# The router's products and the feed-forward's first weights moved into the last join

**Profile.** One profiled execution on the slowest core, in us unless ns is written; L12 is line 12 of the kernel. 1 busy time (PEld: TensorE's weight loads), 2 busy tenths in 40 slices (PEclk: granted clock), 3 DMA queues, 4 the chain that ended last, 5 costly groups with the idle time before them and its releaser, 6 DMA issues. The chain is left out here.

```text
span 3329.7 us, 42400 instructions; the slowest of 8 cores (3266.2 to 3329.7 us)
## 1 busy us (share of the span) xinstructions
PE 2650.2 (80%) x13472; PEld 1119.1 (34%) x13472; DVE 1199.1 (36%) x1923; ACT 1406.3 (42%) x2011; POOL 774.6 (23%) x762
## 2 busy tenths in 40 slices
PE   4999986898886443796997999993277664999998
PEld 2433322432222121343443444441133232344343
DVE  2444435655543231121221222124799862012012
ACT  2688883588885120121221222122675542221221
POOL 1000000233330015353553555430035400000000
PEclk9999998999998666898998999997589986999999
DMA  7498788597788994749257225365523344711011
GB/s 153 78 113 104 100 102 217 173 121 101 99 102 155 213 111 126 206 117 238 39 138 217 39 36 138 81 181 162 173 38 54 67 164 105 154 51 41 16 45 45
DMA packets 104612, 384.13 MB, mean 115 GB/s; under 512 B 47166, under 2 KB 47806, under 8 KB 90816
## 3 DMA queue, kind: packets, MB, share of 16 engines
q0 software_dynamic: 70528, 264.91, 44.7%
q1 hardware_dynamic: 33872, 116.50, 11.6%
HBM read 955.45 MB, written 151.18 MB: 332 GB/s over the span
## 5 line engine op out<-in xcount | busy, mean ns | idle before, releaser
L1509 DVE TENSOR_TENSOR M_gb<-M_sil,M_ps 128x512 bf16<-128x512 f32 x156 | 107.1, 687 | 727.0 <-PE M_ptg L1451 700.9
L1440 PE MATMUL M_ps<-B_wsx,M_xT 128*128 128x512 bf16 x1280 | 297.6, 386 | 35.7 <-DMA B_wsx<-z_w,R_widx 27.3
L1482 ACT ACTIVATE M_gT<-M_ptg 128x512 bf16<-128x512 bf16 x156 | 93.1, 597 | 548.1 <-PE M_pso L1465 493.4
L390 ACT ACTIVATE A_E<-A_S 128x1024 bf16<-128x1024 f32 (+1 forms) x320 | 275.3, 897 | 45.3 <-PE A_S L344 41.5
L390 ACT ACTIVATE B_E<-B_S 128x1024 bf16<-128x1024 f32 (+1 forms) x320 | 272.8, 898 | 50.3 <-PE B_S L344 47.4
L1440 PE MATMUL M_ps<-B_wsy,M_xT 128*128 128x512 bf16 x1216 | 275.3, 379 | 0.4
L1758 PE MATMUL D_psi<-D_U,D_wi 128*128 128x512 bf16 x1024 | 245.1, 382 | 22.3 <-DMA D_wi<-d_wiT 22.3
L1774 PE MATMUL D_pso<-D_wo,D_inter 128*128 128x512 bf16 x1024 | 221.7, 379 | 0.4 <-DMA D_wo<-d_woT 0.4
L1476 ACT ACTIVATE M_sil<-M_ps 128x512 f32<-128x512 f32 x156 | 93.1, 597 | 244.2 <-PE M_ps L1440 214.2
L1440 PEld LDWEIGHTS M_ps<-B_wsx,M_xT 128*128 128x128 bf16 x1280 | 125.8, 99 | 197.8 <-issue 57.0
L377 PE MATMUL B_O<-B_E,B_vaug 128*128 128x512 bf16 (+3 forms) x640 | 167.4, 351 | 7.0 <-DVE B_E L425 6.0
(11 more groups left out here) (300 smaller groups left out, 4208.4 us busy)
## 6 DMA issues: line engine op xcount, KB each, us to landing
z_w<-b_w POOLq DMA_DIRECT2D x24, 2048.0 KB, 22.5
z_w<-b_w POOLq DMA_DIRECT2D x24, 1024.0 KB, 14.7
xm<-J_x SPq DMA_DIRECT2D x48, 512.0 KB, 3.6
J_x<-xm SPq DMA_DIRECT2D x32, 512.0 KB, 5.5
H_x<-xin SPq DMA_DIRECT2D x16, 512.0 KB, 3.6
J_x<-xin SPq DMA_DIRECT2D x16, 512.0 KB, 6.6
z_r<-J_ru SPq DMA_DIRECT2D x16, 512.0 KB, 5.6
W_r<-z_r SPq DMA_DIRECT2D x16, 512.0 KB, 12.3
```

Source lines behind the costliest of these rows:

```text
L390: s.activation(out=E[n % RING][:].rearrange("p (h c) -> p h c", h=2)[:, :, c0:CH], in_=S[n % 2][:].rearrange("p (h c) -> p h c", h=2)[:, : ...
L1440: mm = t.matmul(ps[s % 2][:], xT[:, dt * 128:(dt + 1) * 128], ws[p][:, o:o + CH], start=(dt == 0), stop=(dt == NDT - 1))
L1482: s.activation(out=gT[:], in_=ptg[:, 0:CH], func=AF.Identity).then_inc(gt_out.h, 1)
L1509: v.tensor_tensor(out=gb[:], in0=sil[:], in1=ps3[s % 2][:], op=ALU.mult).then_inc(g_done.h, 1)
```

**Old kernel.**

| | before |
|---|---|
| time, median of 3 runs | 3342.94 us (3342.71 to 3343.95) |
| the profiled execution: its time, and the span of its slowest core | 3331.29 us, 3329.7 us |
| spans of the 8 cores | 3266.2 to 3329.7 us |
| TensorE (PE) busy, of the span | 80% |
| VectorE (DVE) busy | 36% |
| ScalarE (ACT) busy | 42% |
| GpSimd (POOL) busy | 23% |
| mean granted clock of TensorE, slowest core | 0.911 |

**Task.**

```python
def _L1_ffn_ref(hidden_states, gate_W, gate_b, wi_W, wi_b, wo_W, wo_b, lora_A, lora_B):
    x = hidden_states
    logits = jnp.einsum('bsd,ed->bse', x, gate_W) + gate_b
    top1 = jnp.argmax(jax.nn.softmax(logits, axis=-1), axis=-1)
    base = jnp.einsum('bsd,fd->bsf', x, wi_W) + wi_b
    out = jnp.zeros_like(x)
    for i in range(lora_A.shape[0]):
        lora = jnp.einsum('bsr,fr->bsf', jnp.einsum('bsd,rd->bsr', x, lora_A[i]), lora_B[i])
        inter = jax.nn.relu(base + lora)
        expert_out = jnp.einsum('bsf,df->bsd', inter, wo_W) + wo_b
        mask = (top1 == i).astype(x.dtype)[..., None]
        out = out + mask * expert_out
    return out
...
# x: 8 x 2048 x 1024; hidden width F = 4096, 8 experts of rank 4
x = x + _layernorm(attention(_layernorm(x)))
x = x + _layernorm(mixture_of_experts(_layernorm(x)))
x = x + _layernorm(_L1_attn_ref(_layernorm(x), ...))
x = x + _layernorm(_L1_ffn_ref(_layernorm(x), ...))
```

**Patch.**

- The last join also computes the logits and the low-rank values, tile by tile, two iterations after the tile was turned over (the loop of TensorE is two iterations longer), in two further PSUM banks. At its end VectorE adds the gate's bias into `D_L` and copies the low-rank values to SBUF (`D_xs`).
- The four 2 MB loads of `D_wi` and the load of the low-rank weights are issued in the join; the four wait for the output products of the second, fifth, eighth and eleventh tile. The loads of `D_wo` stay in the feed-forward.
- `stage_router` is gone. The choice of the expert, its mask and the turning of the result are the first part of the feed-forward. TensorE first does the 8 matmuls of three hidden blocks, then the 16 transposes in two halves through one PSUM bank, then the three low-rank matmuls; from there on it goes on as before.
- `D_psi` has three banks instead of four.

```diff
@@ -807,7 +807,27 @@
             K.end(q, NU)
 
 
-def stage_join(K, tag, xin, xnew, dst, src, wo, w_ready):
+R4 = 32
+NGL = NEXP + R4
+
+
+class Gate:
+
+
+    def __init__(self, K, es, es_r):
+        self.xam = K.sb(es, "D_xam", [128, T], BF16, high=True)
+        self.wi = K.sb(es, "D_wi", [128, FD4 // 128 * 1024], BF16, high=True)
+        self.bt = K.sb(es, "D_bt", [128, FD4 // 4], BF16, high=True)
+        self.gb, self.pri, self.L, self.eq, self.one = [
+            K.sb(es_r, n, [128, NTT * NEXP], F32, high=True) for n in ("D_gb", "D_pri", "D_L", "D_eq", "D_one")]
+        self.m1, self.key = [K.sb(es_r, n, [128, NTT], F32, high=True) for n in ("D_m1", "D_key")]
+        self.xs = K.sb(es_r, "D_xs", [128, NTT * R4], F32, high=True)
+        self.xa = K.sb(es_r, "D_xa", [128, NTT * R4], BF16, high=True)
+        self.xa4 = K.sb(es_r, "D_xa4", [128, NTT * 128], BF16, high=True)
+        self.wi_ld, self.bt_ld = [K.gsig(f"wi_ld{i}") for i in range(4)], K.gsig("bt_ld")
+
+
+def stage_join(K, tag, xin, xnew, dst, src, wo, w_ready, W, pri_h, Gt):
...
+        gw = K.sb(es, "D_gw", [128, NDT * NGL], BF16)
+        psl = K.ps(es, "D_psl", [128, NTT * NEXP])
+        psx = K.ps(es, "D_psx", [128, NTT * R4])
+        gw_ld, c_ld, lg_done = K.gsig("gw_ld"), K.sig("c_ld", 16), K.sig("lg")
...
+            @blk.gpsimd
+            def _(g):
+                g.dma_start(out=gw[:], in_=W["gateAT"]).then_inc(gw_ld.h, 16)
+                g.dma_start(out=Gt.bt[:], in_=W["BT4"]).then_inc(Gt.bt_ld.h, 16)
+                for f in range(4):
+                    g.wait_ge(*y_mm(3 * f + 2))
+                    g.dma_start(out=Gt.wi[:, f * 8192:(f + 1) * 8192], in_=W["wiT"][:, f * 8192:(f + 1) * 8192]
+                                ).then_inc(Gt.wi_ld[f].h, 16)
+
             @blk.sync
             def _(y):
                 for i in range(NX):
                     y.dma_start(out=xr[i][:], in_=xin[i * 128:(i + 1) * 128, :]).then_inc(x_ld[i].h, 16)
+                y.dma_start(out=Gt.gb[:], in_=W["gate_b"]).then_inc(c_ld.h, 16)
+                y.dma_start(out=Gt.pri[:], in_=pri_h).then_inc(c_ld.h, 16)
...
-                for k in range(NTT + 3):
+                for k in range(NTT + 5):
...
-                    if i >= 0:
+                    if 0 <= i < NTT:
                         t.wait_ge(*u_done(i + 1))
                         if i >= 2:
                             t.wait_ge(*out_done(i - 1))
                         turn_tile(t, K, ptr[i % 2], hb[i % 2], tr_done)
+                    i = k - 5
+                    if i >= 0:
+                        if i == 0:
+                            t.wait_ge(*gw_ld(1))
+                        t.wait_ge(*out_done(i + 1))
+                        for dt in range(NDT):
+                            u = dst[:, dt * T + i * 128:dt * T + (i + 1) * 128]
+                            t.matmul(psl[:, i * NEXP:(i + 1) * NEXP], u, gw[:, dt * NGL:dt * NGL + NEXP],
+                                     start=(dt == 0), stop=(dt == NDT - 1))
+                            mm = t.matmul(psx[:, i * R4:(i + 1) * R4], u, gw[:, dt * NGL + NEXP:(dt + 1) * NGL],
+                                          start=(dt == 0), stop=(dt == NDT - 1))
+                        mm.then_inc(lg_done.h, 1)
...
+                v.wait_ge(*c_ld(2))
+                v.wait_ge(*lg_done(NTT))
+                v.tensor_tensor(out=Gt.L[:], in0=psl[:], in1=Gt.gb[:], op=ALU.add)
+                v.tensor_copy(out=Gt.xs[:], in_=psx[:])
...
-def stage_router(K, U, W, pri_h, xam):
...
-            @blk.tensor
-            def _(t):
-                t.wait_ge(*gw_ld(1))
-                for i in range(NTT):
-                    for dt in range(NDT):
-                        u = U[:, dt * T + i * 128:dt * T + (i + 1) * 128]
-                        t.matmul(psl[:, i * NEXP:(i + 1) * NEXP], u, gw[:, dt * NC_:dt * NC_ + NEXP],
-                                 start=(dt == 0), stop=(dt == NDT - 1))
-                        mm = t.matmul(psx[:, i * R4:(i + 1) * R4], u, gw[:, dt * NC_ + NEXP:(dt + 1) * NC_],
-                                      start=(dt == 0), stop=(dt == NDT - 1))
-                mm.then_inc(mm_done.h, 1)
-                for q in range(4):
-                    t.wait_ge(*rep_done(4))
-                    if q >= 2:
-                        t.wait_ge(*out_done(q - 1))
-                    for j in range(4):
-                        i = q * 4 + j
-                        tr = t.transpose(ptr[q % 2][:, j * 128:(j + 1) * 128], xa4[:, i * 128:(i + 1) * 128],
-                                         K.identb[:])
-                    tr.then_inc(tr_done.h, 1)
-
-            @blk.vector
-            def _(v):
-                v.wait_ge(*c_ld(2))
-                v.wait_ge(*mm_done(1))
-                v.tensor_tensor(out=L[:], in0=psl[:], in1=gb[:], op=ALU.add).then_inc(step.h, 1)
-                first_max(v, L, m1, eq, key, pri, one, step(1), step, 1)
-                v.wait_ge(*step(6))
-                mask = one[:].rearrange("p (t e o) -> p t e o", e=NEXP, o=1).broadcast_to((128, NTT, NEXP, 4))
-                v.tensor_tensor(out=xa[:].rearrange("p (t e r) -> p t e r", e=NEXP, r=4),
-                                in0=psx[:].rearrange("p (t e r) -> p t e r", e=NEXP, r=4), in1=mask,
-                                op=ALU.mult).then_inc(step.h, 1)
-                v.wait_ge(*step(7))
-                for q in range(4):
-                    v.tensor_copy(out=xa4[:].rearrange("p (t c) -> p t c", c=128)[:, :, q * R4:(q + 1) * R4],
-                                  in_=xa[:].rearrange("p (t c) -> p t c", c=R4)).then_inc(rep_done.h, 1)
-
-            @blk.scalar
-            def _(s):
-                for q in range(4):
-                    s.wait_ge(*tr_done(q + 1))
-                    s.activation(out=xam[:, q * 512:(q + 1) * 512], in_=ptr[q % 2][:],
-                                 func=AF.Identity).then_inc(out_done.h, 1)
...
+NPSI = 3
+
+
+def stage_ffn(K, U, Gt, W, xin, xout):
...
-        psi = [K.ps(es, f"D_psi{i}", [128, CH]) for i in range(4)]
+        psi = [K.ps(es, f"D_psi{i}", [128, CH]) for i in range(NPSI)]
+        ptr = K.ps(es, "D_rtr", [128, D], BF16)
         pso = [K.ps(es, f"D_pso{i}", [128, D]) for i in range(2)]
...
-                g.dma_start(out=bt[:], in_=W["BT4"]).then_inc(bt_ld.h, 16)
-                for f in range(4):
-                    g.dma_start(out=wi[:, f * 8192:(f + 1) * 8192], in_=W["wiT"][:, f * 8192:(f + 1) * 8192]
-                                ).then_inc(wi_ld[f].h, 16)
                 for f in range(4):
                     g.dma_start(out=wo[:, f * 8192:(f + 1) * 8192], in_=W["woT2"][:, f * 8192:(f + 1) * 8192]
                                 ).then_inc(wo_ld.h, 16)
...
+                def inner(n):
+                    c, f = n // NF, n % NF
+                    if c == 0 and f % 8 == 0:
+                        t.wait_ge(*wi_ld[f // 8](1))
+                    if n >= NPSI:
+                        t.wait_ge(*i_out(n - NPSI + 1))
+                    o = (f // 8) * 8192 + (f % 8) * 128
+                    for dt in range(NDT):
+                        t.matmul(psi[n % NPSI][:], wi[:, o + dt * 1024:o + dt * 1024 + 128],
+                                 U[:, dt * T + c * CH:dt * T + (c + 1) * CH], start=(dt == 0), stop=False)
+
+                def low_rank(n):
+                    c, f = n // NF, n % NF
+                    q = 32 * (f // 8)
+                    t.matmul(psi[n % NPSI][:], bt[q:q + 32, (f % 8) * 128:(f % 8 + 1) * 128],
+                             xam[q:q + 32, c * CH:(c + 1) * CH], start=False, stop=True,
+                             tile_position=(q, 0)).then_inc(i_mm.h, 1)
+
+                for n in range(NPSI):
+                    inner(n)
+                t.wait_ge(*rep_done(4))
+                for q in range(2):
+                    if q == 1:
+                        t.wait_ge(*xa_out(1))
+                    for i in range(8 * q, 8 * q + 8):
+                        tr = t.transpose(ptr[:, (i % 8) * 128:(i % 8 + 1) * 128], Gt.xa4[:, i * 128:(i + 1) * 128],
+                                         K.identb[:])
+                    tr.then_inc(tr_done.h, 1)
                 t.wait_ge(*bt_ld(1))
+                t.wait_ge(*xa_out(2))
+                for n in range(NPSI):
+                    low_rank(n)
                 for c in range(NCH):
                     for f in range(NF):
                         n = c * NF + f
-                        if c == 0 and f % 8 == 0:
-                            t.wait_ge(*wi_ld[f // 8](1))
-                        if n >= 4:
-                            t.wait_ge(*i_out(n - 3))
-                        o = (f // 8) * 8192 + (f % 8) * 128
-                        for dt in range(NDT):
-                            t.matmul(psi[n % 4][:], wi[:, o + dt * 1024:o + dt * 1024 + 128],
-                                     U[:, dt * T + c * CH:dt * T + (c + 1) * CH], start=(dt == 0), stop=False)
```

(117 more changed lines are left out.)

**Forecast.** It took a chain of stages to bound the hand-over, and TensorE from there to the end. 3342.9 - 39.4 + 5.5 + 2 + 0.5 + 2 = 3313.5, stated as 3312 us as the clock's 2 may not come; 8 times in 10 between 3304 and 3321.

**Outcome.** The kernel now needs 0.57% less time.

The changed kernel takes 3325.43 us (median of 6 runs) against 3342.82 us (6 runs). The ratio to the time before is 0.9943, 95% interval 0.9915 to 0.9971, about 19 us less; the five runs behind it took 3311.9 to 3327.3 us. In some runs, here and in the experiments, one die was on a lower clock and the time some per cent longer: the medians contain them, the ratios and the single times do not. The profiled execution's slowest core, again core 3, spans 3325.7 us.

A forecast was written before the change was run, and what follows sets the result against it.

The forecast's parts named there:

- The hand-over: Between join and feed-forward: the feed-forward's first matmul starts near 2781.3 in place of 2820.73 us, 39.4 us earlier.
- The choice of expert under three hidden blocks, then transposes with TensorE nearly idle: Start of the feed-forward: 24 matmuls hide the choice; two groups of 8 transposes then add about 5.5 us.
- 2 for the clock: Feed-forward, after the transposes: perhaps 2 us added by TensorE's low clock, which may not come.
- 0.5 for three banks: Three banks in place of four cost under 0.5 us, counted as 0.5.
- The join, 2 us: Join: four D_wi loads, 8.4 MB or about 42 us of full DMA time, fit in some 100 us; 2 us added.
- The way to the other side: Join: x tiles queue 10 us behind each 2 MB load, adding some 40 us, time near 3352; slower had chance 0.03.

**Why the prediction was too low.**

The time was forecast as 3312 us, between 3304 and 3321, from a sum of terms around the hand-over; measured were 3325.43 us, 0.9943 of before, 19 us gained where 31 were forecast. The direction was right, one term was far off. Two of the five runs behind the ratio, 3311.9 and 3313.3 us, lay in the range. But the forecast is a ratio of 0.9908, and the intervals of the ratio in both sets of runs of the changed kernel, 0.9915 to 0.9971 and 0.9912 to 0.9958, lie above it.

- **The hand-over.** The forecast: with D_wi loaded and the router's products computed in the join, the feed-forward's first matmul comes 39.4 us earlier. On core 3 the time from the start of the join's last output matmul to that matmul fell from 56.5 to 17.7 us, by 38.8. Right.
- **The choice of expert under three hidden blocks, then transposes with TensorE nearly idle: 5.5 us, 2 for the clock, 0.5 for three banks.** The transposes and their evictions took 5.4 us (2817.23 to 2822.66), the eight matmuls behind them took 3.39 us at a granted clock of 0.54 in place of 1.90, so 1.5 us for the clock, and from the first hidden matmul to the end the kernel took 6.1 us more than before. Right, 2 us too much in sum.
- **The join, 2 us: this term failed.** The step was that an x tile, ordered 14 us ahead of its use and landing in 4.2, leaves room for the D_wi loads because the DMA engines, at 0.47 busy, have time for 8.4 MB more. The time for the bytes was there (with the same bytes in 16 pieces the DMA engines were at 0.99 and the join took no longer than without any D_wi load in it); the latency was not. The join's output matmuls spanned 117.5 us in place of 95.5 on core 3, 22.0 more, and 12.2 to 19.6 more on the other cores; VectorE stood 19.6 us waiting for x tiles. The step also counted only the load. A buffer's load is issued when its previous store has landed, so its chain is store plus load: 2.9 + 4.2 us before, in the 20.0 us from the store's issue to the next tile's use; 16.4 and some 16.6 us, 33.0 in all, with a D_wi load beside each: 13 too many, and the longest wait was 13.7.
- **The way to the other side** was x tiles behind every one of the four loads for 10 us each, 40 us in all. That was the mechanism, at half its size: the delay of one transfer was larger than 10 us (landing in 12.6 to 17.8 us in place of 2.9 to 4.8), but the ring of four x buffers hid most of them, and only delays that met on one buffer showed in full.
- **D_wo.** That five of the other cores waited 7.0 to 13.7 us for D_wo in the kernel before, and would stop, was not in the sum, which was read from core 3 alone, where that wait was 0.4 us. It helped those cores and seldom the slowest one: in 19 later runs of the kernel before, core 3 was the slowest in 16.

The main cause of the measured 19 us, and of the 12 that are missing: on core 3 the change takes 38.8 us off the hand-over, gives 22.0 back in the join and 6.1 behind the feed-forward's first matmul, which leaves 10.7 (16.1 in a second execution, where the join spanned 113.1 us; 18.9 to 29.8 on the other cores). The traces of single executions don't add up to the 19 of the whole time more closely than that. Nearly all of the 22.0 are stalls for x, 19.6 us, because each 2 MB load of D_wi stretches the 512 KB store or load of x beside it from 3 or 4 us to about 16, and store and next load of a buffer wait for each other. With the D_wi loads alone put back into the feed-forward the join spanned 98.0 us, with no wait for x, and the kernel took 3331.78 us, ratio 0.9955 (0.9937 to 0.9972) to before: beside 0.9943 (0.9915 to 0.9971) that part of the change was worth nothing clear, and the gain comes in the main from the router's products and the choice of expert. With the same bytes in 16 pieces, one per tile, the join spanned 97.8 us and the kernel took 12.5 us less than the changed one on the same chip, ratio 0.9893 (0.9856 to 0.9930) to before, which is about 3307 us (3295 to 3319) for a kernel of 3342.8: the forecast of 3312 was that of a join that isn't stalled. With the four loads released a tile further apart each, the longest wait of 13.7 us became 3.07 and the ratio 0.9907.

The Trainium skill, in "DMA: Bandwidth & Descriptors", section "Issuing engines are not separate DMA queues", says that transfers issued by different engines run on the same 16 DMA engines and interleave. The trace agrees: x goes through SyncE's queue and D_wi through GpSimd's, the 16 engines spent 37.2% and 47.0% of the join's time on the two, and the store beside a D_wi load took 16.4 us.

**What to carry to other kernels.**

Whether a transfer can be moved under another stage is two questions: has the stage room for its bytes, and how late may the stage's own small transfers land, store and reload of a ring buffer counted together. Here a large load spread in pieces the size of the stage's own transfers, one per step, was nearly free even though it filled the DMA engines; on core 3 the same bytes in four large loads cost what they were to save. Read such a wait on every core: the slowest core of the kernel before may be the one that lacks it.

**What the runs showed of the hardware.**

A 512 KB transfer through one queue took about as long as the 2 MB transfer beside it in another. With the four loads further apart, the first store, issued 1.2 us behind a D_wi load, let the next x load go 17.0 us after its own issue, and the D_wi loads of that kernel landed as follows:

```profile
DMA to landing us min/median/max: 16.3/17.1/18.9
```

In the changed kernel, whose trace lists no landing of D_wi, the same store took 16.4 us. The reason may lie in the packets. Queues of the changed kernel in the join (packets, MB, share of the 16 engines), and below it of the 16 pieces:

```profile
q0 software_dynamic: 582, 8.40, 47.0%
q1 hardware_dynamic: 4131, 14.10, 37.2%
```

```profile
q0 software_dynamic: 2308, 8.12, 55.4%
q1 hardware_dynamic: 4300, 14.73, 43.4%
```

With 2 MB loads a packet of D_wi writes 14.4 KB (8.40 MB / 582), one of x 3.4 KB (14.10 / 4131): a 2 MB load and a 512 KB transfer of x are both some 150 packets. In 16 pieces a packet of D_wi is 3.5 KB, a piece is again about 150 packets, and pieces, stores and loads of x land in 9.7, 8.5 and 9.6 us (medians). The Trainium skill, "DMA: Bandwidth & Descriptors", section "Queues, rings and completion order", says that each DMA engine takes turns between the queues it has work for, packet by packet. By that rule two transfers of as many packets end together whatever their sizes; these numbers agree with it, but no run here changed the packets alone, and this stays an explanation that was only argued.
